# Routed expert blocks without TensorE's second wait per group

### What is the reference?

```python
E, K = (16, 4)
I_MOE, I_SH = (176, 704)
...
top_vals, top_idx = jax.lax.top_k(probs, K)
top_vals = top_vals / jnp.maximum(top_vals.sum(-1, keepdims=True), 1e-09)
comb = jnp.zeros((N, E), h.dtype).at[jnp.arange(N)[:, None], top_idx].add(top_vals)
g = jnp.einsum('nh,ehi->eni', h, w_gate)
u = jnp.einsum('nh,ehi->eni', h, w_up)
y = jnp.einsum('eni,eih->enh', jax.nn.silu(g) * u, w_down)
routed = jnp.einsum('enh,ne->nh', y, comb)
```

### What was edited?

From the third block on, each of TensorE's four groups had two waits on semaphores. The second one, which says that the buffer to be written is free again, is left out. It holds already when the first wait has passed, or when an earlier wait of TensorE's own queue has, since the engines work in order: for example, VectorE makes the low half of block i's rows only after its gated product of block i - 2. The first two blocks keep their waits, as does the wait for the shared expert's rows.

```diff
@@ turn_block
                 pe.wait_ge(s_h_loaded[i % RING], 16 * (i // RING + 1))
-                if i >= 2:
-                    pe.wait_ge(s_hT_low, i - 1)
                 for k in range(KD):
@@ block_gate_up
                 pe.wait_ge(s_hT_low, i + 1)
-                if i >= 2:
-                    pe.wait_ge(s_hid, i - 1)
                 for k in range(KD):
@@ turn_hidden
                 pe.wait_ge(s_hid, i + 1)
-                if i >= 2:
-                    pe.wait_ge(s_hidT_low, i - 1)
                 nc.tensor.transpose(HIDT_B[i % 2][0:MAIN, 0:P], hid_b[i % 2][:, 0:MAIN], id_sb[:, :])
@@ block_down
                 pe.wait_ge(s_hidT_low, i + 1)
                 if i < 2:
                     pe.wait_ge(s_sh_kept, BG * FRONT_G)
-                else:
-                    pe.wait_ge(s_y_kept, i - 1)
                 for n, (s, m) in enumerate(PARTS):
```

### What did one profiled run look like?

The page is one execution under the profiler, slowest core; times in us unless marked ns, Lnnn a source line. Parts: engine busy times, 40 slices in busy tenths (PEclk is TensorE's granted clock), DMA queues, the critical chain, the costliest instruction groups (busy, mean ns, idle before and its releaser), DMA issues.

```text
span 921.2 us, 17668 instructions
## 1 busy us (share of the span) xinstructions
PE 901.7 (98%) x5590; PEld 795.2 (86%) x5590; DVE 580.0 (63%) x1381; ACT 497.3 (54%) x1379; POOL 271.5 (29%) x218
## 2 busy tenths in 40 slices
PE   8999999999999999998999999999998999999997
PEld 6898989898989898987988878888887888888887
DVE  6754545545454545366555666885778766666788
ACT  3644454545454554553454546755566666666732
POOL 3030302104003021027000044477755444444400
PEclk9999999999999999999999999999999999999999
DMA  6999999401010010012000120143937334436392
GB/s 204 340 300 288 284 277 290 108 4 49 1 52 1 3 52 1 1 52 92 24 1 23 60 95 23 43 174 127 360 98 253 118 111 122 122 109 225 122 303 92
DMA packets 81284, 115.24 MB, mean 125 GB/s; under 512 B 6953, under 2 KB 69806, under 8 KB 80944
## 3 DMA queue, kind: packets, MB, share of 16 engines
q1 hardware_dynamic: 38144, 55.80, 18.8%
q10 hardware_dynamic: 36192, 41.12, 16.8%
q0 software_dynamic: 6864, 17.19, 5.2%
HBM read 54.35 MB, written 59.60 MB: 124 GB/s over the span
## 4 chain that ended last, share of the span: by engine, by line
PE 90%; DVE 6%; ACT 2%; issue 1%; POOL 0%; DVEq 0%; ACTq 0%; POOLq 0%
PE bank L1552 50%; PE bank L1960 8%; PE bank L1659 6%; PE bank L1638 6%; PE bank L1980 4%; PE bank L1647 3%; PE bank L1912 3%; PE bank L1984 2%; PE bank L1939 2%; PE bank L1969 1%; PE bank L1970 1%; PE bank L1560 1%; PE bank L1819 1%; PE bank L1569 1%; DVE acc L1526 1%
## 5 line engine op out<-in xcount | busy, mean ns | idle before, releaser
L989 DVE TENSOR_TENSOR hid_area<-bank,hid_area 112x128 fp32r<-112x128 f32 (+3 forms) x321 | 136.5, 425 | 142.4 <-ACT hid_area L736 107.3
L1552 PE MATMUL bank<-tok_area,arena_a 128*128 128x512 f32 x762 | 205.6, 406 | 0.2
L1552 PEld LDWEIGHTS bank<-tok_area,arena_a 128*128 128x128 f32 x762 | 137.2, 190 | 25.5 <-issue 1.0
L719 ACT ACTIVATE work<-bank,negm 128x128 f32<-128x128 f32 x256 | 90.5, 368 | 95.8 <-DVE negm L1051 95.7
L712 ACT ACTIVATE work<-bank,bqk_sb 128x512 f32<-128x512 f32 x128 | 88.3, 690 | 71.1 <-PE bank L1552 68.5
L1552 PE MATMUL bank<-arena_a,tok_area 128*128 128x256 f32 x768 | 108.2, 291 | 0.0
L653 POOL DMA_INDIRECT ys<-y_ring,dest x79 | 79.2, 1003 | 98.3 <-ACT y_ring L896 89.7
L435 POOL TENSOR_TENSOR arena_a<-raw,fixed 128x1536 fp32r<-128x1536 f32 x7 | 19.2, 2747 | 284.8 <-DMA bv_sb<-in_bv 284.8
L1960 PE MATMUL bank<-wE,hid_area 128*128 x474 | 95.7, 337 | 2.7 <-issue 2.4
L1552 PEld LDWEIGHTS bank<-arena_a,tok_area 128*128 128x128 f32 x768 | 96.6, 192 | 0.0
L1552 PE MATMUL bank<-hid_area,x_area 128*128 128x512 f32 x384 | 96.0, 399 | 0.0
(11 more groups left out here) (191 smaller groups left out, 1588.1 us busy)
## 6 DMA issues: line engine op xcount, KB each, us to landing
hs<-h_even ACTq DMA_DIRECT2D x1, 36448.0 KB, 151.8
work<-hs SPq DMA_DIRECT2D x79, 134.0 KB, 2.2
we_raw<-in_we SPq DMA_DIRECT2D x16, 608.0 KB, 8.1
y_all<-ys SPq DMA_DIRECT2D x8, 1024.0 KB, 11.5
raw<-in_wqkv SPq DMA_DIRECT2D x8, 768.0 KB, 5.4
work<-in_x SPq DMA_DIRECT2D x4, 512.0 KB, 5.8
acc<-h_even SPq DMA_DIRECT2D x1, 2048.0 KB, 18.8
raw<-in_w SPq DMA_DIRECT2D x2, 1024.0 KB, 5.8
```

The costliest lines, as they stand in the source:

```text
L719: last = nc.scalar.activation(probs[:, m, i], SC_BANK[m][:, i * T:i * T + T], ACT.Exp, bias=negm[:, m, i:i + 1], scale=SCALE, accum_out=rs ...
L989: return nc.vector.tensor_tensor(target, whole, high.bitcast(f32), ALU.subtract)
L1552: last = nc.tensor.matmul(out_ap, stationary(s), moving(m), start=start and i == 0, stop=stop and i == len(PARTS) - 1)
```

### How fast was the old version?

| | |
|---|---|
| median of three runs | 927.97 us (925.65 to 932.4) |
| span of the profiled execution | 921.2 us |
| granted TensorE clock, mean | 0.995 |
| TensorE busy with matmuls | 901.7 us, 98% |
| VectorE busy | 580.0 us, 63% |
| ScalarE busy | 497.3 us, 54% |
| GpSimd busy | 271.5 us, 29% |
| share of TensorE in the chain that ended last | 90% |

### Did it help?

The edit saved 1.0% of the run time.

With the four waits left out the kernel took 918.2 us (918.14 to 919.63, four runs) beside 929.47 us (925.65 to 932.4, four runs) for the kernel before; the ratio is 0.9895, with a 95% interval of 0.9868 to 0.9922. By the ratio that is 9.8 us less.

What follows compares the result with a forecast made beforehand. TensorE's own matmuls were taken to bound the routed stage, about 165 us of 921.2 us, with waits costing only queue time. Of at most 13 us, up to 7 us from two waits, 6 us was taken: 922 us, range 915 to 929.

Steps and rivals of the forecast that it cites:

- That the time would fall, and how far it could: Routed stage: 6 us less, 922 us; faster by over 1% had 0.24, within 1% 0.73.
- The ceiling: First hidden transpose and three down matmuls of a block: excess 0.07 and 0.10 us, 13 us over 79 blocks at most.
- That the waits hold nothing up by their data: Routed stage: none of the removed waits blocks on data for long; they cost only TensorE's queue time as instructions.
- That only the two waits right before the late matmuls would give time back: Waits before hidden transposes and down product return up to 0.09 us a block, 7 us; the other two nothing.
- The size of one wait: TensorE's queue: no row shows a wait's own cost, so about 46 ns, as a register operation there.
- That part of the late start would stay, for the expert's load and the register operations: Before hidden transposes and down product: part of the excess stays, so 6 us was taken as the gain.
- No gain, or slower: Waits pass during the expert's load anyway, or accesses collide, ending at 930 us; slower by over 1% had 0.03.
- a loss through moved accesses: Earlier issue moves two engines' accesses against each other, and the time ends slower, at 930 us.

### Why was the prediction right in its range and wrong in its step?

The main cause of the gain is the time that TensorE's queue spends on wait instructions, also when they wait for nothing. With four waits of the same number and places put back, on semaphores that had long reached their value, the block took 2.168 us (110 us for 761 matmuls, 15 to a block), as before the change (2.171), and not the 2.020 us after it; the kernel took 928.5 us, beside 925.32 us for the kernel before on the same chip. Such a wait is shown with 51 ns, and four in a row started 0.1 us apart. The Trainium skill, in Perfetto Trace Analysis, under Sequencer-only Instruction, says that the profiler's window of such an instruction holds its execution alone, and not fetch, decode and the wait ahead of it. The 51 ns shown beside the 0.1 us spacing agree with that as far as fetch and decode go. For the wait they do not agree throughout: instructions ahead of gate and up that held two waits were shown with up to 1.95 us, so there a wait lay inside the window.

- **That the time would fall, and how far it could.** The forecast was 922 us with a range of 915 to 929 us; 918.2 us came. The ratio, 0.9895 (0.9868 to 0.9922), lies just beyond the 1% for which the forecast had a chance of 0.24 only. The ceiling, 0.07 us a block from the late first hidden transpose and 0.10 us from the late down matmuls, 13 us over 79 blocks, held: a steady block lost 0.151 us, and the stage from its first to its last hidden transpose went from 173.9 to 164.0 us. Over the whole stage a block took 2.23 us before and 2.10 after (the 78 steps from the first to the last hidden transpose), both more than in the steady stretch, so the whole stage gained less than 77 times 0.151 us.

- **That the waits hold nothing up by their data.** Right: with other semaphores in their place, reached long before, the time was that of before.

- **That only the two waits right before the late matmuls would give time back.** This step failed. With the two waits before the row transposes and before gate and up left out alone, which was to bring nothing, the kernel took 917.94 us beside 925.32 us, and a block 2.063 us. With four wait instructions in front of the row transposes, whose weight loads had had no idle time at all, it took 930.02 us and a block 2.273 us. What the queue saved at the first two places made it earlier at the later ones: without those two waits alone, the idle time before the hidden transposes fell from 11.9 to 5.5 us and that before the down product from 7.5 to 3.8. The place is not without effect: the last two waits left out alone brought a block to 2.030 us, a somewhat larger gain, by one trace of each. Why was not tried; the last two stand behind the expert's load, which costs the queue 0.3 us before it can go on.

- **The size of one wait.** It was taken as 46 ns, that of a register operation of the same queue. The row of a wait says 51 ns, and the spacing says 0.1 us. So the sum of 0.09 us a block for the two that count was too small, and two waits alone gave 0.141 us where they stood last.

- **That part of the late start would stay, for the expert's load and the register operations.** This failed also, and it made the forecast gain, 6 us, too small beside the 9.8 us that the ratio gives. Load and register operations are still there, with 0.30 us and 46 ns each, and yet on average over the steady stretch the first hidden transpose came down from 0.174 to 0.127 us and the three down matmuls from 0.471 to 0.359, nearly the pace of their neighbours, 0.11 and 0.35. So with the queue further ahead nearly all of the late start was gone, and not just the waits' own share. The pieces of one block in the chain after, 0.22 + 0.96 + 0.11 + 0.11 + 0.35 + 0.24 us, sum to 1.99 us, so the block of 2.020 us is nearly all matmuls at that pace. By this estimate a further wait left out would bring 0.03 us a block at most; it was not tried.

- **No gain, or slower.** The waits did not pass behind the expert's load for nothing, as the time fell. Of a loss through moved accesses nothing was seen in the steady stretch: gate and up kept 0.96 us for six matmuls.

### What carries over to other kernels?

Where an engine runs small instructions back to back, compare its groups' pace with that of the same shape elsewhere: a busy share of 100% hid 0.15 us a block here. Then add up what its queue does in a block, waits and register loads included, and leave out each wait that is implied by another that the queue has already passed. Waits at every place tried cost time here, though not the same time, and the gain ended near the time of the matmuls alone, 1.99 of 2.020 us. A wait on a semaphore that is long reached, put in for the old one, tells in one run whether the instruction or the data cost the time.

### What did the runs show of the hardware that was not expected?

- A wait instruction of TensorE's queue is shown with 51 ns and takes about 0.1 us of the queue, with one semaphore or with two: the four that were put in a row had two each, and a wait on one semaphore ahead of the down product started 0.1 us before the queue's next instruction.
- A second wait of a group is an instruction of its own, except in the 14 blocks where it shares one with the first wait. The Trainium skill, in Perfetto Trace Analysis, under Identifying Dependency Chains, says that an instruction which waits on several engines may get event-semaphore instructions ahead of it; the trace agrees, with 77 of them on each line of a second wait in the kernel before.
- Four wait instructions cost 0.253 us a block in one place and 0.148 us (2.168 less 2.020) spread over four. The reason is open: with the heap, the register load of the next expert also took longer, 0.37 us in the median where it had 0.30.
